# Distance-2 stage of the second Hadamard transform moved from TensorE to VectorE for three of four tiles, with reordered calls

**Profile.** How to read it: one execution, slowest core, us unless ns; L and a number is a source line. 1 busy time by engine, 2 the same in 40 slices (tenths; PEclk the granted TensorE clock), 3 DMA queues, 4 the chain that set the end, 5 groups by cost and what they waited for, 6 DMA issues and landing times.

```text
span 116.4 us, 3179 instructions; the slowest of 8 cores (114.1 to 116.4 us)
## 1 busy us (share of the span) xinstructions
PE 109.4 (94%) x1311; PEld 88.9 (76%) x1311; DVE 82.9 (71%) x151; ACT 76.7 (66%) x129; POOL 49.0 (42%) x60
## 2 busy tenths in 40 slices
PE   5999999999999999996999999998979999999990
PEld 1747999989999698785887787777859759767460
DVE  2467579509992588393996878767789879778861
ACT  5018795782949997669689489775999747283200
POOL 2000000089339944853758695597185008120100
PEclk9999999999999999999999999999999999999999
DMA  3799799999400067810000000000000002000222
GB/s 49 183 285 293 229 308 364 354 325 297 184 3 0 1 202 226 285 38 6 0 0 0 17 6 11 0 6 0 0 3 6 0 0 87 9 0 0 93 90 90
DMA packets 5870, 11.78 MB, mean 101 GB/s; under 512 B 672, under 2 KB 1056, under 8 KB 5856
## 3 DMA queue, kind: packets, MB, share of 16 engines
q1 hardware_dynamic: 5728, 11.45, 31.6%
q0 software_dynamic: 128, 0.13, 0.4%
HBM read 10.53 MB, written 1.05 MB: 99 GB/s over the span
## 4 chain that ended last, share of the span: by engine, by line
PE 70%; ACT 12%; DMA 6%; issue 5%; DVE 4%; ACTq 0%
PE bank L418 24%; PE bank L577 13%; DMA hid<-downT 6%; PE bank L557 5%; PE bank L600 4%; PE bank L373 4%; PE bank L392 3%; ACT u L861 3%; PE bank L535 3%; PE bank L411 3%; PE bank L479 2%; ACT wo_hi L745 2%; PE bank L488 2%; PE bank L623 2%; PE bank L505 2%
## 5 line engine op out<-in xcount | busy, mean ns | idle before, releaser
L1346 POOL TENSOR_TENSOR wv_lo<-v_kd,wv_hi 128x1024 fp32r<-128x1024 f32 x2 | 4.7, 2394 | 21.0 <-ACT wv_hi L740 21.0
L577 PE MATMUL bank<-had_signs,u_hi 128*128 128x512 f32 x32 | 13.1, 409 | 0.0
L577 PE MATMUL bank<-had_signs,u_lo 128*128 128x512 f32 x32 | 12.6, 394 | 0.0
L1359 POOL TENSOR_TENSOR s<-s,srow 128x512 f32<-128x512 f32 x8 | 9.0, 1130 | 7.1 <-DVE srow L1067 7.0
L288 POOL TENSOR_TENSOR gT<-gT 128x256 f32<-128x256 f32 x12 | 9.2, 790 | 5.5 <-ACT gT L799 5.3
L1392 POOL TENSOR_SCALAR sc<-sc,wsum 128x1 f32<-128x1 f32 x4 | 2.4, 606 | 18.3 <-DVE sc L1155 18.3
L1045 DVE SCALAR_TENSOR_TENSOR s<-bank,cst_sb 128x512 f32<-128x512 f32 x8 | 5.3, 686 | 6.2 <-PE bank L479 6.2
L418 PE MATMUL bank<-h_hi,wq_hi 128*128 128x256 f32 x32 | 9.4, 293 | 0.0
L418 PE MATMUL bank<-h_hi,wq_lo 128*128 128x256 f32 x32 | 9.0, 281 | 0.0
L418 PE MATMUL bank<-h_lo,wq_hi 128*128 128x256 f32 x32 | 9.0, 281 | 0.0
L761 ACT ACTIVATE k_bd<-bank,slot_mask 128x256 f32<-128x256 f32 x16 | 6.6, 470 | 2.7 <-PE bank L418 1.9
(11 more groups left out here) (145 smaller groups left out, 336.8 us busy)
## 6 DMA issues: line engine op xcount, KB each, us to landing
x_in<-x SPq DMA_DIRECT2D x4, 256.0 KB, 6.2
k_bd<-wkT SPq DMA_DIRECT2D x4, 256.0 KB, 6.4
s<-wqT SPq DMA_DIRECT2D x4, 256.0 KB, 7.7
v_kd<-wvT SPq DMA_DIRECT2D x1, 1024.0 KB, 11.8
late<-upT SPq DMA_DIRECT2D x1, 1024.0 KB, 15.3
hid<-upT SPq DMA_DIRECT2D x1, 1024.0 KB
late<-downT SPq DMA_DIRECT2D x1, 1024.0 KB, 7.0
hid<-downT SPq DMA_DIRECT2D x1, 1024.0 KB
```

The lines of the kernel that those rows point to most:

```text
L577: mm = pe.matmul(dst, piece[:, 4 * half + m, :], block_signs[m], start=(m == 0 and piece is u_hi), stop=(m == 3 and piece is u_lo))
L1346: pool.tensor_tensor(part(w_lo["wv"], *k), staged("wv", *k), part(w_hi["wv"], *k).bitcast(F32), ALU.subtract).then_inc(p_wvlo, 1)
L1359: pool.tensor_tensor(s[:, c % 2, heads(r), :], s[:, c % 2, heads(r), :], srow[:, 2, heads(r)].unsqueeze(2).broadcast_to([P, 8, T]), ALU.mu ...
```

**Starting point.**

- median of 3 runs: 118.99 us (118.41 to 120.12)
- profiled execution, its own time: 118.24 us
- its span, slowest core (all cores 114.1 to 116.4): 116.4 us
- PE busy: 109.4 us, 94%
- DVE busy: 82.9 us, 71%
- ACT busy: 76.7 us, 66%
- POOL busy: 49.0 us, 42%
- shares of the chain that ended last: PE 70%, ACT 12%, DMA 6%, issue 5%, DVE 4%
- granted TensorE clock: 1.00 of full speed in every stretch

**Computes.**

```python
h   = einsum("bct,bcd->bdt", x, W1[idx1]) + bias[idx1]     # a 64x64 matrix picked per sequence
x   = x + attention(h, Wq, Wk, Wv, Wo)                     # causal ALiBi softmax over 64 tokens
g   = einsum("bct,bcd->bdt", x, W2[idx2])
# feed-forward block, each linear layer is hbitlinear:
def hbitlinear(v, w):
    v = fwht(v)                                            # normalised Walsh-Hadamard transform of a row
    scale = 127 / max(max|v| of the row, 1e-5)
    vq = clip(round(v * scale), -127, 127) / scale         # 8 bits per token
    return vq @ ternary(w).T                               # w rounded to -1, 0, 1 times mean|w|
u   = relu(hbitlinear(g, w_up)) ** 2                       # 512 -> 1024
out = x + hbitlinear(u, w_down)                            # 1024 -> 512
```

**Modification.** For tiles 0, 1 and 2 `hadamard2` no longer combines blocks at distance 2: each half now makes, in banks 0 and 1, two groups of four matmuls of 256 columns, in place of eight of 512 columns. ScalarE copies bank 1 to the new buffer `hid_upper` (`copy_upper`), and VectorE adds and subtracts bank 0 and that copy (`last_stage`, two calls a tile) into `hid`, from which `max2` and `scale_y2` now read. The copy of all of tile 0's transform (`copy_hid`) goes. Tile 3 keeps the old form. At the end `keep_clock` has 2 matmuls instead of 5, `fill_c` and its 2 matmuls are gone, `last_down` doesn't wait for `add_out(2)`, and `add_out(2)` stands behind the two last copies. The calls of all engines stand in a new order; the lists of TensorE and VectorE are shown from the feed-forward block on.

```diff
+PAIRED = (0, 1, 2)
...
+        hid_upper = sb("hid_upper", [P, FF // 2])
...
         def transformed(f):
-            return (ps45, ps01, ps01, ps45)[f]
+            return ps45 if f == LAST else ps01
...
                 else:
                     pe.wait_ge(a_relu, 2 * f)
-                    pe.wait_ge(a_hid, 1)
...
+            neighbour_signs = (had_signs[:, 0].unsqueeze(1).broadcast_to([P, 2, P]), had_signs[:, 0:2])
+
             def hadamard2(f, half):
 
                 if f == 0:
                     pe.wait_ge(d_had, 2)
-                elif f == 1:
                     pe.wait_ge(a_pt, 2 * NPAIR)
-                elif f == 2:
-                    pe.wait_ge(a_y2, f)
+                elif f < LAST:
+                    pe.wait_ge(d_hid, 2 * f)
                 pe.wait_ge(d_ulo, 2 * f + half + 1)
+                if f in PAIRED:
+                    for apart in range(2):
+                        dst = bank[apart][:, half * 2 * P:(half + 1) * 2 * P]
+                        for odd in range(2):
+                            for piece in (u_hi, u_lo):
+                                mm = pe.matmul(dst, piece[:, 4 * half + 2 * apart + odd, :], neighbour_signs[odd],
+                                               start=(odd == 0 and piece is u_hi), stop=(odd == 1 and piece is u_lo))
+                    mm.then_inc(s_f2, 1)
+                    return
                 dst = transformed(f)[:, half * 4 * P:(half + 1) * 4 * P]
...
             def last_down():
                 pe.wait_ge(d_last_q2t, 1)
-                pe.wait_ge(d_out, LAST)
                 for n in range(2):
...
             hadamard1(0)
             o_product(1)
             turn_p(2, 0)
             turn_p(2, 1)
+            w_total(1)
             cond2(1)
+            scores(3)
+            v_product(3)
+            hadamard1(1)
             turn_q1(0)
-            scores(3)
+            pv(2)
             up(0, 0)
-            pv(2)
             up(0, 1)
-            hadamard1(1)
             o_product(2)
-            hadamard2(0, 0)
-            cond2(2)
+            turn_q1(1)
             turn_p(3, 0)
             turn_p(3, 1)
-            hadamard2(0, 1)
-            pv(3)
-            turn_q1(1)
-            hadamard1(2)
+            cond2(2)
             up(1, 0)
             up(1, 1)
+            pv(3)
+            hadamard2(0, 0)
+            hadamard1(2)
+            hadamard2(0, 1)
             o_product(3)
             turn_q1(2)
             cond2(3)
             up(2, 0)
             up(2, 1)
-            turn_q2(0)
+            hadamard2(1, 0)
             hadamard1(3)
-            hadamard2(1, 0)
             hadamard2(1, 1)
             turn_q1(3)
-            down(0)
+            turn_q2(0)
             up(3, 0)
             up(3, 1)
             hadamard2(2, 0)
             hadamard2(2, 1)
             turn_q2(1)
+            down(0)
             hadamard2(3, 0)
             down(1)
             turn_q2(2)
             hadamard2(3, 1)
             down(2)
-            keep_clock(5, up_w[:, 0, :], bank[7])
+            keep_clock(2, up_w[:, 0, :], bank[7])
             last_turn_q2(1)
             last_turn_q2(0)
-            fill_c(3, 2)
             last_down()
...
-            def copy_hid():
-
-                act.wait_ge(a_fround, 4)
-                act.wait_ge(s_f2, 2)
-                act.activation(hid[:, 0, :], ps45[:, :], ACT.Copy).then_inc(a_hid, 1)
+            def copy_upper(f):
+                nth = PAIRED.index(f)
+                if f == 0:
+                    act.wait_ge(a_fround, 4)
+                act.wait_ge(s_f2, 2 * f + 2)
+                if nth >= 1:
+                    act.wait_ge(d_hid, 2 * nth)
+                act.activation(hid_upper[:, :], bank[1], ACT.Copy).then_inc(a_upper, 1)
 
             def scale_y2(f):
                 act.wait_ge(d_scale2, f + 1)
                 if f >= 1:
                     act.wait_ge(d_q2, f)
                 cols = slice(0, FF // 2 if f == LAST else FF)
-                src = hid[:, 0, :] if f == 0 else transformed(f)
+                src = hid[:, f % 2, :] if f == 0 or f in PAIRED else transformed(f)
                 act.activation(y2[:, cols], src[:, cols], ACT.Copy, scale=sc2[:, f % 2, 4:5]).then_inc(a_y2, 1)
...
+            def last_stage(f, n):
+
+                dve.wait_ge(a_upper, f + 1)
+                if f < 2:
+                    dve.wait_ge(a_fround, 4)
+                if f == 2:
+                    dve.wait_ge(a_y2, 1)
+                by_pairs = "p (far n) -> p far n"
+                dve.tensor_tensor(hid[:, f % 2, :].rearrange("p (far two n) -> p far two n", far=2, two=2)[:, :, n],
+                                  bank[0].rearrange(by_pairs, far=2), hid_upper[:, :].rearrange(by_pairs, far=2),
+                                  (ALU.add, ALU.subtract)[n]).then_inc(d_hid, 1)
+
             def max2(f):
-                if f == 0:
-                    dve.wait_ge(a_hid, 1)
+                if f in PAIRED:
+                    dve.wait_ge(d_hid, 2 * f + 2)
                 else:
                     dve.wait_ge(s_f2, 2 * f + 2)
-                src = hid[:, 0, :] if f == 0 else transformed(f)[:, :]
+                src = hid[:, f % 2, :] if f == 0 or f in PAIRED else transformed(f)[:, :]
                 dve.tensor_reduce(sc2[:, f % 2, 0:1], src, AX.X, ALU.max, apply_absolute_value=True).then_inc(d_max2, 1)
...
+            farthest_stage(0, 1)
+            add_x(2)
+            lo_u(0, 0)
+            lo_u(0, 1)
+            split_o(3)
+            farthest_stage(1, 0)
+            farthest_stage(1, 1)
+            max1(2)
             clip(1, 1)
-            max1(2)
-            split_o(3)
             scale1(2)
+            last_stage(0, 0)
+            last_stage(0, 1)
+            round1(2)
+            add_x(3)
             max2(0)
-            round1(2)
+            lo_u(1, 0)
+            turn_g(3)
             scale2(0)
-            farthest_stage(1, 0)
-            add_x(3)
-            farthest_stage(1, 1)
-            round2(0)
-            turn_g(3)
-            lo_u(1, 0)
             lo_u(1, 1)
             farthest_stage(2, 0)
             max1(3)
+            round2(0)
             scale1(3)
             farthest_stage(2, 1)
+            last_stage(1, 0)
             round1(3)
+            last_stage(1, 1)
+            lo_u(2, 0)
             max2(1)
-            lo_u(2, 0)
+            lo_u(2, 1)
             scale2(1)
-            lo_u(2, 1)
-            add_out(0)
+            last_square()
             round2(1)
-            last_square()
             farthest_stage(3, 0)
+            last_stage(2, 0)
+            last_stage(2, 1)
             lo_u(3, 0)
             max2(2)
             scale2(2)
+            add_out(0)
             farthest_stage(3, 1)
             round2(2)
             lo_u(3, 1)
+            add_out(1)
             last_max2(0)
             last_limit()
-            add_out(1)
             last_max2(1)
             scale2(3)
             last_round2()
-            add_out(2)
             last_copy_q2t(1)
             last_copy_q2t(0)
+            add_out(2)
             last_add_out(0)
             last_add_out(1)
```

More of the change, by code:

```diff
@@ L183, in adaln_attn_ffn @@
         a_uhi = sem("a_uhi")
-        a_hid = sem("a_hid")
+        a_upper = sem("a_upper")
         a_q1t = sem("a_q1t")
@@ L221, in adaln_attn_ffn @@
         d_lastmax = sem("d_lastmax")
+        d_hid = sem("d_hid")
         d_max2 = sem("d_max2")
@@ L373, in keep_clock @@
                     pe.matmul(dst, bf[:, 0:P], bf[:, 0:512], start=True, stop=True)
[L375 to L383, removed]
             def condition(dst, rows, w, on_top=False):
@@ L661, in _ @@
             qk(11)
-            v_product(0)
             qk(12)
             qk(13)
-            w_total(0)
+            v_product(0)
             turn_p(0, 0)
             turn_p(0, 1)
-            v_product(1)
+            w_total(0)
+            qk(14)
             scores(1)
             pv(0)
-            qk(14)
-            v_product(2)
+            qk(15)
+            v_product(1)
             o_product(0)
             turn_p(1, 0)
-            qk(15)
             turn_p(1, 1)
             cond2(0)
-            w_total(1)
             scores(2)
             pv(1)
-            v_product(3)
+            v_product(2)
             hadamard1(0)
@@ L877, in _ @@
             copy_qk(3)
+            split_columns("wq", 2)
             copy_qk(4)
-            split_columns("wq", 2)
+            copy_qk(5)
             split_columns("wq", 3)
             copy_hi(2)
-            copy_qk(5)
             copy_hi(3)
             copy_qk(6)
+            copy_qk(7)
             split_w("wv", 0)
-            copy_qk(7)
             split_w("wv", 1)
@@ L889, in _ @@
             copy_qk(9)
-            exp(0, 0)
             copy_qk(10)
             copy_qk(11)
+            exp(0, 0)
+            copy_qk(12)
             exp(0, 1)
-            copy_v(0)
+            copy_qk(13)
             split_wo()
```

(121 more changed lines are left out.)

**Estimate beforehand.** TensorE was taken to set the pace where the change acts, VectorE and the longer chain in the late tiles; 118.99 less 2.2 us (about 1.8 from tile 0, 0.4 at the end) gave 116.8 us, range 113.8 to 119.4 us.

**Outcome.** The kernel now needs 3.3% more time.

| | before | after |
|---|---|---|
| median | 119.39 us (118.41 to 120.12, 4 runs) | 123.05 us (122.81 to 123.27, 4 runs) |
| ratio | | 1.033 (95% interval 1.027 to 1.039): slower |
| profiled execution, its time | 118.24 us | 123.27 us |
| span, slowest core | 116.4 us | 121.5 us |
| granted clock, mean of each core | 1.00 (one core 0.997) | 0.958 to 0.986 |

A forecast was written before the change was run, and what follows sets the result against it.

The forecast's parts named there:

- The relief of TensorE: Second Hadamard product of tiles 0 to 2: 256-column matmuls take about 1.9 us instead of 3.74, freeing 1.8 us a tile.
- the relief of tile 0: Tile 0's second Hadamard product: about 1.8 us saved stays in the total, because VectorE idles more there.
- The late tiles: Late stretch: VectorE's 17.0 of 20 us becomes 21.2; with the longer chain, nearly all gain of tiles 1 and 2 is lost.
- The shorter end: Kernel end: three fewer filling matmuls free 0.65 us, of which 0.4 us was counted.
- The rival I named: TensorE waits out each tile's added chain: 5.7 us against 5.5 gained, plus 1.2 lost; 120.0 us; slower by over 2%: 0.12.

**Why the prediction was wrong.**

**The main cause.** The kernel became slower, 123.05 against 119.39 us, because the new order makes TensorE wait early for a small sum. TensorE stood 1.71 us ahead of the small product that adds up the up-weights' absolute values, `w_total(0)` (after 0.49 and 0.34 us ahead of the two softmax turns), with the next query product standing behind it. Putting that one call behind the query product, and nothing else, brought 119.55 us: the ratio to before went from 1.033 to 1.010. The granted clock also fell from 1.00 to 0.50 behind the wait, for about 3 to 7 us on every core. But with eight idle matmuls in the wait, which kept the clock at 1.00 there, the ratio was still 1.031. So the early loss is for the most part that of the wait; a profiled execution shows 1.2 us less in that stretch with the clock held, but the times hardly do, and the clock's share stays open. A second, later wait of 2.5 us, ahead of the turn of tile 3's rounded rows (`turn_q1(3)`), with a drop to 0.50 on several cores made the next 0.8%: with nine idle matmuls in that wait the clock held and the ratio was 1.002. Together these are 3.1 of the 3.3%.

**The step that failed: the reordering taken as free.** The prediction priced the moved stage, in which it put down relief and added work, and had no term for the new order of the calls. The changed kernel has `w_total(0)` behind the softmax turns where it stood ahead of them, and the cast of the identity in the middle of the first softmax; these parts of the lists are not among those shown. The cast took 2.46 us instead of 0.22 and VectorE's sum ahead of `w_total(0)` 1.35 instead of 0.16, each ending with the GpSimd operation beside it. With the cast alone put back, the kernel took 120.15 us (ratio 1.012). It is this place and not the new order as a whole: with the moved stage put into the old lists the kernel took 123.33 us (ratio 1.041).

The Trainium skill, "SBUF — State Buffer", section "Who interferes with whom", states that VectorE and GpSimd share one pair of ports as an exclusive lock: a cast that uses both ports, or a VectorE instruction with two SBUF inputs beside a GpSimd instruction that reads SBUF, waits until the other has ended. The trace agrees: the cast ended at 30.38 us and the sum at 40.43 us, GpSimd's operations at 30.30 and 40.42 us.

**The relief of TensorE: right in size, worth nothing.** I counted 1.8 us a tile from matmuls of 256 in place of 512 columns, and the new product did start a matmul every 0.12 us. I let the relief of tile 0 reach the end in full (1.8 us). It did not: from the first softmax turn to the start of tile 3's output product, the stretch that holds tile 0's product, the kernel with `w_total(0)` put back behind the query product and the late wait filled took 45.2 us, and the one with the stage in the old lists 45.1 us, against 45.0 before. TensorE's waits in that stretch of the former add up to 2.1 and 2.3 us on two cores (0.75 to 0.92 us for the low part of tile 1's attention output, 0.44 us for the copy of V, 0.27 us for GpSimd's turn of the second conditioning, the rest at the early place), against 2.1 and 1.5 us on two cores before. That does not account for the 1.8 us, and where the relief went stays open.

**The late tiles: the loss as predicted, for the most part by another mechanism.** I wrote that the late tiles would become bound by VectorE, whose 17.0 of 20 us would become 21.2, and by the longer chain of copy, sum, difference and maximum, and that nearly all of the gain of tiles 1 and 2 would be lost. The gain was lost: from the start of tile 3's output product to the end of its second Hadamard product it is 25.7 us before and 25.9 us after where the clock held. But VectorE's load is the smaller part of the reason. With the sums cut from 512 to 8 columns, about 3 us less on VectorE, that stretch was 25.1 us on the one core whose clock held, and its first part, up to `turn_q1(3)`, went only from 11.82 to 11.48 us. And 1.95 us of added TensorE work did not lengthen that first part at all. By the traces tile 3's own chain of steps over four engines sets it: before, the rounded rows that `turn_q1(3)` needs were ready at 93.28 us and TensorE took them at 93.85, so no more than 0.57 us of its relief could have shown there. Before, sixteen matmuls of 3.74 us covered the steps between tile 3's first Hadamard product and `turn_q1(3)`; after, eight of 1 us stand there, and TensorE waits 2.5 us. No run shortened a step of that chain, so this part is read from the traces and not shown by an experiment.

**The shorter end: held.** I counted 0.4 us. From the end of the last Hadamard product, taken as the start of the call behind it, to the end of the last VectorE operation it was 107.88 to 114.23 = 6.35 us before and 113.22 to 119.16 = 5.94 us after.

**The rival I named.** My way to the slow side was that TensorE waits out the added chain in each tile, 120.0 us. With the stage put into the old lists this kind of wait appeared (1.19, 1.45 and 3.28 us) and the kernel took 123.33 us; my placing of one copy, 2.6 us after the product that it copies, may have a part in that. In the changed kernel the larger loss came before the stage ran at all. The prediction had 116.8 us with a range to 119.4 us; neither the early wait nor any fall of the clock was in it.

**What to carry to other kernels.**

When a change reorders calls, follow each moved call to the one that waits for it, and look at what the other engines do at its new place: here the order of two neighbouring calls was worth 2.3% of the time. An engine that is busy for 94% and makes 70% of the chain need not give back what it is relieved of: look how long its next inputs have been ready when it takes them (here 0.57 us), follow the last tile's own chain of steps, and ask which of the saved work lies on it and which only covers a wait. Where relief opens a wait on TensorE, look at the clock as well; what a drop costs differed here between two places (0.8% late, nothing clear early).

**What the runs showed of the hardware.**

A VectorE operation on 128x1 elements took 1.35 us instead of 0.16 beside a running GpSimd subtraction, and a 128x128 cast 2.46 us instead of 0.22; the VectorE reduction of 2048 elements a row, started at 36.81 beside GpSimd's work, kept its time (2.23 us, and 2.23 before). A wait of 2.5 us on TensorE was followed by the level 0.50 on some cores and not on others of one execution (four of eight after, seven of eight with the calls swapped); on such cores the stretch behind it took 1.0 to 1.6 us longer. With 1.95 us of idle matmuls in that wait, every core's mean granted clock was 0.999 or more in the profiled execution, and the kernel was 0.8% faster. Waits of 0.49, 0.34 and 1.71 us close together were followed by 0.50 on all eight cores; with eight idle matmuls in the last of them the clock stayed at 1.00 there.
